# Cross-attention kernel: stacked keys copied within SBUF instead of through DRAM

## The edit

Each piece of the keys is copied straight from k_parts to k_stack, in 8 transfers of 64 rows instead of 2 stores and 4 loads of 128 rows, so 24 a batch. There are two k_parts buffers, one for each u, and the wait of VectorE before it overwrites k_parts is on the copies of two batches ago. The scratch k_turn is gone.

```diff
-K_COPIES = 4
+K_LOADS = 8
-K_STORES = 2
+        k_parts1 = sb("k_parts1", [P, 2 * NKV], F16)
-        k_parts = halves(2 * NKV).rearrange("p (a k) -> p a k", a=2)
+        k_parts = [halves(2 * NKV).rearrange("p (a k) -> p a k", a=2),
+                   k_parts1[:, :].rearrange("p (a k) -> p a k", a=2)]
-        k_turn = nc.dram_tensor("k_turn", (2, 2, 2, 64, NKV), F16).ap()
...
             if stacked is not None and c < 3:
-                dve.wait_ge(k_stored[c], stacked)
+                dve.wait_ge(k_stacked[u][c], stacked)
...
-        def store_keys(queue, u, piece):
-            c, k0, k1 = K_PIECES[piece]
-
-            for half in range(2):
-                queue.dma_start(k_turn[u, half].rearrange("a p k -> p a k")[:, :, k0:k1],
-                                k_parts[64 * half:64 * half + 64, :, k0:k1]).then_inc(k_stored[piece], 16)
-
         def stack_keys(queue, u, piece):
+
             c, k0, k1 = K_PIECES[piece]
-            for half in range(2):
-                rows = k_turn[u, half].rearrange("a (x g) k -> (a x) g k", g=4)[:, :, k0:k1]
-                for c in range(2):
-                    at = 64 * half + 32 * c
-                    queue.dma_start(k_stack[u][at:at + 32, :, k0:k1], rows).then_inc(k_stacked[piece], 16)
+            for a in range(2):
+                for copy in range(2):
+                    for half in range(2):
+                        at = 64 * half + 32 * copy + 16 * a
+                        queue.dma_start(k_stack[u][at:at + 16, :, k0:k1], k_parts[u][64 * half:64 * half + 64, a, k0:k1])\
+                            .then_inc(k_stacked[u][piece], 16)
...
             if i in (0, 4, 8):
-                pe.wait_ge(k_stacked[i // 4], 16 * K_COPIES * (b + 1))
+                pe.wait_ge(k_stacked[u][i // 4], 16 * K_LOADS * ((b - u) // 2 + 1))
...
                 for u in range(2):
-                    for piece, (c, k0, k1) in enumerate(K_PIECES):
-                        sp.wait_ge(s["turn_out"], turn(j, 4 + 4 * u + c) + 3)
-                        store_keys(nc.sync, u, piece)
                     if u == 1 and not last:
                         sp.wait_ge(s["turn_ps"], turn(j, 15) + 1)
                         load_context(2 * j + 4, 0)
-                    for piece in range(3):
-                        sp.wait_ge(k_stored[piece], 16 * K_STORES * (2 * j + 3 + u))
+                    for piece, (c, k0, k1) in enumerate(K_PIECES):
+                        sp.wait_ge(s["turn_out"], turn(j, 4 + 4 * u + c) + 3)
                         if piece == 0:
                             sp.wait_ge(s["score_ps"], NB * (2 * j + 1 + u))
                         stack_keys(nc.sync, u, piece)
```

More of the change, by code:

```diff
@@ L180, in perceiver @@
         gq_sb = small[:, 128:128 + NQ]
-        q_back = k_parts[:, 0, 0:4 * P]
+        q_back = k_parts[0][:, 0, 0:4 * P]
         row_neg = small[:, 258:259]
@@ L200, in perceiver @@
         ctx_in = [sem("ctx_in0"), sem("ctx_in1")]
-        k_stored = [sem("k_stored0"), sem("k_stored1"), sem("k_stored2")]
-        k_stacked = [sem("k_stacked0"), sem("k_stacked1"), sem("k_stacked2")]
+        k_stacked = [[sem("k_stacked%d%d" % (u, piece)) for piece in range(3)] for u in range(2)]
         PE, V, A, G = nc.tensor, nc.vector, nc.scalar, nc.gpsimd
@@ L369, in pe_values, with dve_keys @@
             return mm
-        def dve_keys(dve, c, bank, stacked, high):
+        def dve_keys(dve, u, c, bank, stacked, high):
             k0, n = KCH[c]
-            hi, lo = k_parts[:, 0, k0:k0 + n], k_parts[:, 1, k0:k0 + n]
+            hi, lo = k_parts[u][:, 0, k0:k0 + n], k_parts[u][:, 1, k0:k0 + n]
             if stacked is not None and c < 3:
-                dve.wait_ge(k_stored[c], stacked)
+                dve.wait_ge(k_stacked[u][c], stacked)
             V.tensor_scalar(hi, ps[:, bank, 0:n], bias("x_bk"), None, ALU.add).then_inc(s["k_high"], 1)
@@ L553, in dve_turn @@
                 b = 2 * j + 2 + u
-                dve_keys(dve, c, bank, 16 * K_STORES * b, 4 * b + c + 1)
+                dve_keys(dve, u, c, bank, 16 * K_LOADS * (j + 1), 4 * b + c + 1)
             else:
@@ L756, in _ @@
                 sp.wait_ge(s["turn_out"], c + 1 + 2)
-                store_keys(nc.sync, 0, piece)
-            for piece in range(3):
-                sp.wait_ge(k_stored[piece], 16 * K_STORES)
                 stack_keys(nc.sync, 0, piece)
@@ L764, in _ @@
                 sp.wait_ge(s["turn_out"], AHEAD - 4 + c + 1 + 2)
-                store_keys(nc.sync, 1, piece)
                 if piece == 0:
@@ L768, in _ @@
                     sp.dma_start(ctx_sb[0], ctx_t[2, :, :]).then_inc(ctx_in[0], 16)
-            for piece in range(3):
-                sp.wait_ge(k_stored[piece], 2 * 16 * K_STORES)
                 stack_keys(nc.sync, 1, piece)
@@ L1144, in _ @@
                 dve.wait_ge(s["turn_ps"], i + 1)
-                dve_keys(dve, i, 6 + i % 2, None, i + 1)
+                dve_keys(dve, 0, i, 6 + i % 2, None, i + 1)
             norm_dve(dve, "norm1")
@@ L1155, in _ @@
                 dve.wait_ge(s["turn_ps"], i + 1)
-                dve_keys(dve, i - 12, 6 + i % 2, 16 * K_STORES, i - 7)
+                dve_keys(dve, 1, i - 12, 6 + i % 2, None, i - 7)
             dve.wait_ge(s["first_set"], 3)
```

## What the kernel has to compute

```python
# B=32, Nq=64, Nkv=1601, Cq=128, context width 96, 16 heads of 8
q = (query @ Wq + bq).reshape(B, Nq, H, D).transpose(0, 2, 1, 3)
k = (key_value @ Wk + bk).reshape(B, Nkv, H, D).transpose(0, 2, 1, 3)
v = (key_value @ Wv + bv).reshape(B, Nkv, H, D).transpose(0, 2, 1, 3)
attn = jnp.clip(jnp.einsum('bhqd,bhkd->bhqk', q, k) * scale, -CLAMP, CLAMP)
attn = jax.nn.softmax(attn, axis=-1)
x = jnp.einsum('bhqk,bhkd->bqhd', attn, v).reshape(B, Nq, Cq)
return x @ Wo + bo
```

## Where the time went without the edit

| | us |
|---|---|
| median of 3 runs | 959.58 (947.78 to 960.59) |
| profiled execution, its own time | 953.09 |
| its span in the profile | 951.3 |
| TensorE matmul busy | 826.9 (87%) |
| TensorE matmul busy between 120 and 400 us | 263.12 of 280, granted clock 0.98 |
| ScalarE busy in that stretch | 194.76 |
| VectorE busy in that stretch | 132.34 |
| DMA engines busy in that stretch | 80%, 173 GB/s |
| TensorE weight loads waiting for a transfer from k_turn | 0.4 in 2 waits |

### Profiler output for the unedited kernel

How to read it: one execution, slowest core, us unless ns; L and a number is a source line. 1 busy time by engine, 2 the same in 40 slices (tenths; PEclk the granted TensorE clock), 3 DMA queues, 4 the chain that set the end, 5 groups by cost and what they waited for, 6 DMA issues and landing times.

```text
span 951.3 us, 35522 instructions
## 1 busy us (share of the span) xinstructions
PE 826.9 (87%) x15910; PEld 563.9 (59%) x15910; DVE 506.4 (53%) x812; ACT 493.2 (52%) x552; POOL 91.9 (10%) x70
## 2 busy tenths in 40 slices
PE   6799999999899989999999899969656669977977
PEld 2457677667577677677677576735212245456466
DVE  3765744544535535535445445247699663354564
ACT  2156677767667667677667677823300122241522
POOL 2000000000000000000000000000256420000000
PEclk9999999999999999999999999989797799997989
DMA  7588587887796895896887797301100000000001
GB/s 201 134 261 192 128 193 174 174 183 169 152 196 150 170 193 140 177 206 148 165 186 174 156 194 166 93 3 42 26 0 0 0 1 1 0 1 1 0 1 45
DMA packets 88400, 109.31 MB, mean 115 GB/s; under 512 B 10048, under 2 KB 83776, under 8 KB 88000
## 3 DMA queue, kind: packets, MB, share of 16 engines
q1 hardware_dynamic: 88256, 107.09, 50.3%
HBM read 78.20 MB, written 27.28 MB: 111 GB/s over the span
## 4 chain that ended last, share of the span: by engine, by line
PE 71%; DVE 19%; issue 6%; DMA 2%; ACT 1%; DVEq 0%; SPq 0%; ACTq 0%
PE PS L452 17%; PE PS L367 11%; PE PS L488 11%; PE PS L357 10%; DVE arena L1223 4%; PE PS L244 4%; DVE arena L1215 3%; DVE arena L377 2%; DVE arena L379 2%; PE PS L684 2%; PE PS L252 2%; DMA arena<-ctx_t 2%; PE PS L231 2%; PE PS L425 2%; PE PS L933 1%
## 5 line engine op out<-in xcount | busy, mean ns | idle before, releaser
L527 ACT ACTIVATE arena<-PS 128x1024 f32<-128x1024 f32 (+1 forms) x416 | 403.0, 1021 | 195.3 <-PE PS L488 195.1
L452 PE MATMUL PS<-arena 128*32 128x128 f32 x6656 | 234.9, 274 | 15.1 <-issue 15.1
L452 PEld LDWEIGHTS PS<-arena 128*32 128x32 f32 x6656 | 191.8, 110 | 62.0 <-issue 52.4
L415 DVE COPY arena<-PS 128x512 f32<-128x512 f32 (+1 forms) x128 | 74.1, 589 | 185.0 <-PE PS L367 185.0
L488 PE MATMUL PS<-arena 64*128 64x128 f16 (+1 forms) x3328 | 137.1, 220 | 10.2 <-issue 7.3
L488 PEld LDWEIGHTS PS<-arena 64*128 64x128 f16 (+1 forms) x3328 | 98.4, 97 | 53.4 <-issue 31.1
L377 DVE TENSOR_SCALAR arena<-PS,WA 128x512 f16<-128x512 f32 (+1 forms) x128 | 81.0, 633 | 92.2 <-PE PS L357 92.0
L367 PE MATMUL PS<-WA,arena 96*32 96x128 f32 (+1 forms) x3264 | 116.5, 277 | 7.7 <-issue 5.3
L357 PE MATMUL PS<-arena,WA 96*32 96x512 f32 (+1 forms) x1024 | 110.3, 523 | 11.2 <-DMA arena<-ctx_t 8.1
L367 PEld LDWEIGHTS PS<-WA,arena 96*32 96x32 f32 (+1 forms) x3264 | 84.3, 109 | 22.9 <-issue 7.2
L432 POOL TENSOR_TENSOR arena<-arena,WA 128x512 f16<-128x512 f32 x32 | 33.3, 1041 | 555.5 <-PE PS L452 528.6
(11 more groups left out here) (181 smaller groups left out, 702.9 us busy)
## 6 DMA issues: line engine op xcount, KB each, us to landing
arena<-k_turn SPq DMA_DIRECT2D x256, 128.0 KB, 4.1
arena<-ctx_t SPq DMA_DIRECT2D x32, 600.4 KB, 6.2
arena<-k_turn SPq DMA_DIRECT2D x128, 144.2 KB, 4.1
k_turn<-arena SPq DMA_DIRECT2D x128, 128.0 KB, 3.0
k_turn<-arena SPq DMA_DIRECT2D x64, 144.2 KB, 2.9
WB<-w_b SPq DMA_DIRECT2D x1, 3402.5 KB, 13.9
arena<-arena SPq DMA_DIRECT2D x12, 128.0 KB, 2.4
X<-x_t SPq DMA_DIRECT2D x1, 1024.0 KB, 8.8
```

The source lines that it names most:

```text
L415: return V.tensor_copy(v_sb[u][0:rows, 4 * g:4 * g + n, :, 0:16], ps[0:rows, bank, 0:n * P].rearrange("p (n h m) -> p n h m", n=n, h=PAIRS))
L452: mm = PE.matmul(ps[32 * c:32 * c + 32, 4 + u, r * P:(r + 1) * P], v_sb[u][0:rows, i, h, :], p_sb[buf][0:rows, h * P:(h + 1) * P], start=( ...
L527: A.activation(p_sb[P_RING[NB * u + i]][0:rows, :].rearrange("p (a n) -> p a n", a=2), ps[0:rows, 2 * par:2 * par + 2, :], ACT.Exp, scale= ...
```

## Measured

| | before | after |
|---|---|---|
| median | 956.19 us (4 runs, 947.78 to 960.59) | 1031.49 us (4 runs, 1028.92 to 1034.21) |
| profiled execution, its own time | 953.09 us | 1032.39 us |
| its span | 951.3 us | 1030.6 us |

A forecast was written before the change was run, and what follows sets the result against it. TensorE was taken to bound the attention, with the sync queue's 24 copies delaying a context load: 2.2 us x 13 pairs = +28 us, less some 5, on 959.58 us, given as 981 us, range 950 to 1008.

The forecast's parts named there:

- The round trip through DRAM is off the critical path, so to remove it gives nothing by itself: Attention stage: TensorE is the limit, its waits for k_turn sum to 0.4 us, so removing the round trip shortens nothing.
- The context load of the second batch is delayed behind 24 copies, and the delay returns in every pair: Sync queue: the context load goes out about 6 us later, lands 0.9 to 2.3 us late, again in every pair.
- 24 copies take 24 x 0.65 = 15.6 us: Sync queue, second batch: copies start at 343.8 us, issue no cheaper for fewer rows, and end at 359.4.
- the 2.2 us of a pair: Forecast delay in each steady pair from the late context load, entered in the sum as about 2.2 us x 13.
- The delay costs its own length: TensorE at the second batch's next keys: the sum counted only the context's lateness, about 2.2 us a pair.
- Some 5 us come back from lighter DMA traffic: TensorE's stalls: lighter DMA traffic might shorten them, taking some 5 us off the forecast loss.
- Number of pairs: Attention loop: the delay was multiplied by 13 steady pairs, giving +28 us.
- The way in which it would not be slower: Copies issue in 0.54 us or less, or context lands under 5 us: about 955 us; chances 0.37 within 2%, 0.10 faster.
- The sum itself: Whole kernel: +28 us less some 5 us against a median of 959.58 us, given as about 981 us, slower by 2.3%.

## Looking back

### Why the prediction was right in its mechanism and wrong in its size

The forecast was 981 us, in a range of 950 to 1008; measured were 1031.49 us, against 956.19 before. Main cause of the measured outcome: the sync queue issues its transfers one after the other, 24 copies in 15.9 to 19.8 us, which is 0.66 to 0.83 us each, and the change raises the transfers of the stacked keys from 36 to 48 a pair of batches. Of these, 24 now stand between the moment at which the old stacked keys of a pair's second batch are done with and the load of the context, the input from which TensorE projects that batch's next keys; before, there were 12. TensorE then waits for the context 6.0 us in each of 14 pairs (84.2 us).

- **The round trip through DRAM is off the critical path, so to remove it gives nothing by itself.** No run contradicts it: after the change no wait of TensorE is for the stacked keys, and before it such waits were 0.4 us. That the path within SBUF isn't the loss was shown from the other side: the kernel through DRAM, with only the second batch's 12 loads of stacked keys cut into 24, took 1027.70 us in a single run, against 954.98 before.
- **The context load of the second batch is delayed behind 24 copies, and the delay returns in every pair.** Right. The wait ends each time with this load. Only one, of 4.3 us near the start, was left when half of the copies were left out (925.71 us), and the waits shrank to 37.0 us when the load was put ahead of the last eight copies (988.86 us).
- **24 copies take 24 x 0.65 = 15.6 us.** This is the step that failed first. From the second pair on the 24 copies of the second batch took 17.7 to 19.8 us, 0.77 each in the mean. Most of them take 0.59 us and a gap of 0.04 to 0.05, as the twelve copies late in the kernel before had foretold (7.55 us together), but 59 of these 384 take over 1.0 us, up to 2.0. The loads that the loop had before were paced at 0.70 us (12 in 8.41 us), and this pace of the loop itself was the better guide, though still too low. In the pair looked at, the 24 copies took 18.94 us, so the context goes out 3.3 us later than forecast; that alone lifts the 2.2 us of a pair to about 5.5, near the 6.0 measured.
- **The delay costs its own length.** It costs more: behind each of the 14 waits the granted clock is 0.50, the lower level of 1.2 GHz, for 3 to 6 us, and eight key matmuls take 1.93 us where they take 1.07 at 2.4 GHz. TensorE's matmuls took 18.1 us more in total, 1.3 us for each such pair. The Trainium skill, "TensorE: Matmul & The Clock Gate", section "Part 1: The HAM clock gate", has the clock set by how busy the array has been lately; the granted clock of 0.50 right behind the wait agrees. The sum had no such term.
- **Some 5 us come back from lighter DMA traffic.** Too little: 22.8 us of other idle time came back. The stops without a named releaser on the lines of the attention's matmuls fell from 27.7 us (15.1, 7.3 and 5.3) to 7.0 (4.4, 2.0 and 0.6) while the DMA share fell from 0.77 to 0.42. But the traffic is not all of it: in the kernel through DRAM with the loads cut in two, which moves the bytes of the kernel before and only takes longer over them (share 0.63), they fell to 13.7 us. With the keys copied as one piece instead of three they were 130.5 us.
- **Number of pairs.** 13 was put in, 14 have the wait.
- **The way in which it would not be slower (0.54 us an issue, or the context landing in under 5 us).** Neither came. The context did land a little sooner, after 5.6 us in the median where it had been 6.2.
- **The sum itself.** 959.58 + 28 - 5 is 982.6 us and not 981; the slip is small beside the miss.

The sum with the measured terms: 84.0 + 18.1 - 22.8 = 79.3 us of span, 951.3 to 1030.6. What the forecast also lacked is the second limit behind the first. With that context load issued from ScalarE's queue instead, the kernel still took 989.79 us, since the 48 copies and the other context load occupy the sync queue for 39.0 us a pair, and a pair had taken 36.6 before. The order of the queue is worth about 42 us of the loss (1031.49 - 989.79), its sheer occupation the other 33 or so.

The Trainium skill, "DMA: Bandwidth & Descriptors", section "Issuing engines are not separate DMA queues", says that starting DMAs from several engines saves only the sequencer's time to start them, "which is usually small relative to the DMA itself". Here it isn't small: a copy holds the queue for 0.59 us in the median and lands after about 3 us, and the DMA engines were only 42% busy while TensorE waited for what the queue issued late. "Perfetto Trace Analysis" of the same skill, section "DMA Instruction — HWDGE (DVE, Sync)", has the profiled time of such an instruction hold the lock wait and the making of the descriptors. Whether the issues of over 1.0 us are such lock waits, no run here shows. They appear in the kernel through DRAM with its loads cut in two as well (1.69 us at 341.85, 1.24 at 346.13 us), so they don't hang on the path within SBUF.

### What to carry to other kernels

Count the transfers that a queue has to issue in one period, multiply by the pace that the trace shows in that same loop, and compare with the period: bytes saved don't help a queue that is paid by the piece. Then look at what stands behind a burst in the same in-order queue: a load whose own deadline has nothing to do with the burst inherits its delay, and moving it within the queue only helps as far as the queue has slack left. The repeated waits of 4 to 8 us here also lowered the granted clock behind them, so put such a term into the sum.

### What the runs showed of the hardware

- The time of an issue on the sync queue hardly goes with size or path: 0.66 us for 200.1 KB within SBUF (5.31 us for 8), 0.66 to 0.83 for 64.0 to 72.1 KB within SBUF (15.94 to 19.80 us for 24), 0.77 for as much from DRAM (18.37 us for 24), 0.70 for 128.0 to 144.2 KB from DRAM (8.41 us for 12). The context loads of 600.4 KB, which stand alone in the queue, took 0.33 us.
- Rows of 3202 bytes rather than 1024 to 1154 made the copies within SBUF dearer, not cheaper. The kernel's DMA traffic was as large (80.84 and 80.87 MB) and took 45.1% of 16 engines over 1136.9 us, which is 513 us of all 16, against 29.4% over 1030.6, which is 303 us. A copy of 200.1 KB landed after 8.5 to 9.4 us, one of 64.0 KB after about 3.1.
- TensorE stops in places where the program has no wait. With copies in short rows the stops in the attention grow with the DMA share: 5.6 us at 0.32 (half of the copies left out), 7.0 at 0.42, 13.7 at 0.63 (through DRAM, loads cut in two), 27.7 at 0.77 (the kernel before). The share is not all: with the long rows they are 130.5 us at 0.64.
- These stops end behind a packet of the program: in the kernel before, all 18 stops of 0.4 us and more between 40 and 625 us end 1.2 to 1.8 us after the end of a 16 KB packet of the instruction queue, and with the long rows 38 of 42 end 1.3 to 1.9 us after one. What TensorE lacks in them is thus very probably its own instructions.
